# Sorting, expert and packed stages of a two-layer decoder: row scatter, first decode and normalisation in other places

## What was changed

Rope attention gets hooks that normalise tiles 0 to 11 in its slots and scatter them to DRAM; tiles 12 to 15, and the scatter of tile 11, follow at its end. ctx_t is split into its two parts during the ternary stage by GpSimd, through DRAM. The expert sublayer reloads sorted rows, loads the split ctx_t and the first packed group itself. It transposes each batch of rows ahead of the pairs that need it, runs the three second-expert pairs after twelve tiles, takes the statistics of those twelve tiles at once and scales them on ScalarE, and transposes the normalised batches 0 and 1 between pairs, 2 and 3 behind the last. The first packed group is decoded in twelve parts behind pairs 3 to 14.

```diff
+class NormSchedule:
+    def __init__(self, core, scope):
+        self.core, self.norm = core, RowNorm(core, scope)
+    def due(self, step, h, late):
+        b, k = divmod(Attention.HU * (step - 5) + h - late, 2 * Attention.HU)
+        return TB * b + k if 0 <= b < NB - 1 and k < TB else None
+    def norm_vector(self, dve, step, h):
+        t, ready = self.due(step, h, 0), self.due(step, h, TB)
+        if t is not None:
+            self.norm.take_stats(dve, t)
+        if ready is not None:
+            self.norm.scale_row(dve, ready)
+    def norm_scalar(self, act, step, h):
+        counted = self.due(step, h, 0)
+        if counted is not None and counted % TB == TB - 1:
+            self.norm.take_root(act, counted // TB)
+    def last_vector(self, dve):
+        for t in range(3 * TB, NT):
+            self.norm.take_stats(dve, t)
+        for t in range(3 * TB, NT):
+            self.norm.scale_row(dve, t)
...
+class SortRows(NormSchedule):
...
+    def scatter(self, pool, t):
+        pool.wait_ge(self.norm.done, t + 1)
+        pool.indirect_dma_start(self.sorted_x, bass.IndirectOffsetOnAxis(ap=self.core.place[:, t:t + 1], axis=0),
+                                self.core.x[:, t * D:(t + 1) * D], None).then_inc(self.core.rows_sorted, 16)
+    def gpsimd(self, pool, step, i, j):
+        t = self.due(step, 2 * i + j, TB + 1)
+        if t is not None:
+            self.scatter(pool, t)
+    def scalar_end(self, act):
+        self.norm.take_root(act, NB - 1)
+    def gpsimd_end(self, pool):
+        for t in range(3 * TB - 1, NT):
+            self.scatter(pool, t)
+        pool.wait_ge(self.core.rows_sorted, 16 * NT)
...
+class SideSplit:
...
+    def gpsimd(self, pool):
+        nc = self.core.nc
+        for i in range(len(self.pieces)):
+            hi, lo = self.part[i % 2]
+            pool.wait_ge(self.loaded[i % 2], 16 * (i // 2 + 1))
+            if i >= 2:
+                pool.wait_ge(self.stored[i % 2], 32 * (i // 2))
+            nc.gpsimd.tensor_copy(hi[:], self.raw[i % 2][:]).then_inc(self.hi_done, 1)
+            pool.wait_ge(self.hi_done, i + 1)
+            nc.gpsimd.tensor_tensor(lo[:], self.raw[i % 2][:], hi[:], ALU.subtract).then_inc(self.lo_done, 1)
...
+        side = SideSplit(core, scope, [(rows(ctx_t, c), *(rows(m, c) for m in ctx_t_parts)) for c in range(DC)])
...
-                  output_projection(core, cfg, wo, ot, bias_o), scope)
+                  output_projection(core, cfg, wo, ot, bias_o), scope, extra=SortRows(core, sorted_x, scope).hooks())
...
+class FirstGroup:
...
+    def vector(self, dve, n, part):
+        nc, at = self.core.nc, slice(n * PIECE, (n + 1) * PIECE)
+        q, scale, two14 = self.packed[:, at], self.scales[:, at], W_SCALE * 2.0 ** 14
+        if part == 0:
+            dve.wait_ge(self.loaded, 96)
+            if n:
+                dve.wait_ge(self.w_lo_done, 2 * n)
+            nc.vector.tensor_scalar(self.s_hi[:], scale, two14, None, ALU.mult).then_inc(self.scale_done, 1)
+            self.bits(0, q)
+            dve.wait_ge(self.scale_done, 2 * n + 1)
+            nc.vector.scalar_tensor_tensor(self.s_lo[:], scale, two14, self.s_hi[:], ALU.mult, ALU.subtract
+                                           ).then_inc(self.scale_done, 1)
+        if part == 1:
+            self.bits(1, q)
+            for e in range(2):
+                dve.wait_ge(self.bits_done, 4 * n + 2 * e + 2)
+                nc.vector.tensor_tensor(self.code[e][:], self.mag[e][:], self.sign[e][:], ALU.bitwise_or
+                                        ).then_inc(self.code_done, 1)
+        if part == 2:
+            dve.wait_ge(self.scale_done, 2 * n + 2)
+            for e in range(2):
+                dve.wait_ge(self.code_done, 2 * n + e + 1)
+                nc.vector.tensor_tensor(self.w[e][0][:, at], self.values(e), self.s_hi[:], ALU.mult
+                                        ).then_inc(self.w_hi_done, 1)
+    def gpsimd(self, pool, n):
+        at = slice(n * PIECE, (n + 1) * PIECE)
+        for e in range(2):
+            pool.wait_ge(self.w_hi_done, 2 * n + e + 1)
+            self.core.nc.gpsimd.tensor_tensor(self.w[e][1][:, at], self.values(e), self.s_lo[:], ALU.mult
+                                              ).then_inc(self.w_lo_done, 1)
...
+def expert_ffn(core, a, sorted_x, ctx_t_parts, first):
...
+    order = list(range(0, 3 * TB)) + list(range(NT, NT + E - 1)) + list(range(3 * TB, NT))
+    PAIRS, SPLITS_END = len(order), 3 * TB + E - 1
+    flip_before = {0: 0, TB: 1, 2 * TB: 2, 3 * TB: 3}
+    norm_flip_before = {SPLITS_END + 2: 0, SPLITS_END + 3: 1}
+    decode_at = {3 + k: divmod(k, FirstGroup.PARTS) for k in range(FirstGroup.PARTS * NB)}
...
-        split_from_dram(core, [(ctx_t, w[0], w[1])])
...
+        ranges = ((0, 3 * TB), (3 * TB, NT))
...
+            @block.sync
+            def _(sp):
+                def reload(b):
+                    sp.dma_start(x[:, b * TB * D:(b + 1) * TB * D].rearrange("p (t d) -> p t d", t=TB),
+                                 sorted_x[b * S:(b + 1) * S, :].rearrange("(t p) d -> p t d", p=P)).then_inc(reloaded[b], 16)
+                reload(0)
+                for tile, dram in zip(w, ctx_t_parts):
+                    sp.dma_start(tile[:].rearrange("p (c n) -> p c n", c=DC), features(dram)).then_inc(w_loaded, 16)
+                for b in range(1, NB):
+                    reload(b)
+                load_packed(sp, a, 0, first.packed, first.scales, first.loaded)
...
+                def flip(b, use, norm):
+                    if norm:
+                        pe.wait_ge(norm_done, TB * (b + 1))
+                    else:
+                        pe.wait_ge(reloaded[b], 16)
+                    for c in range(DC):
+                        bank = inner_bank[(use + c) % 4]
+                        if use + c >= 4:
+                            pe.wait_ge(bank_free, use + c - 3)
...
+                flips(0)
                 t, e = which(0)
+                pe.wait_ge(w_loaded, 32)
                 inner(0, t, e)
-                for n in range(PAIRS):
+                for p in range(PAIRS):
                     now = e
-                    if n + 1 < PAIRS:
-                        t, e = which(n + 1)
-                        inner(n + 1, t, e)
-                    outer(n, now)
+                    flips(p + 1)
+                    if p + 1 < PAIRS:
+                        t, e = which(p + 1)
+                        inner(p + 1, t, e)
+                    outer(p, now)
+                for k, b in enumerate((2, 3)):
+                    flip(b, last_use(k), True)
...
+                highs(0)
+                for p in range(PAIRS):
+                    act.wait_ge(inner_done, p + 1)
+                    if p >= 2:
+                        act.wait_ge(gu_done, p - 1)
+                    nc.scalar.activation(silu[p % 2][:], inner_bank[bank_use(p) % 4][:], ACT.Silu).then_inc(silu_done, 1)
+                    act.wait_ge(gu_done, p + 1)
+                    if p >= 2:
+                        act.wait_ge(y_done, p - 1)
+                    nc.scalar.copy(gu_part[0][p % 2][:], gu[p % 2][:]).then_inc(hi_done, 1)
+                    if p == SPLITS_END:
+                        root(0)
+                        act.wait_ge(shift_done, 1)
+                        scale_rows(range(0, 2 * TB))
+                    if p == SPLITS_END + 1:
+                        scale_rows(range(2 * TB, 3 * TB))
+                    highs(p + 1)
+                root(1)
+                act.wait_ge(shift_done, 2)
+                high(2, last_use(0))
+                scale_rows(range(3 * TB, NT))
+                high(3, last_use(1))
...
+                def take_stats(k, needed):
+                    lo, hi = ranges[k]
+                    dve.wait_ge(added, needed)
+                    for t in range(lo, hi):
+                        nc.vector.bn_stats(stats[:, 6 * t:6 * t + 6], x[:, t * D:(t + 1) * D]).then_inc(stats_done, 1)
+                    for t in range(lo, hi):
+                        dve.wait_ge(stats_done, t + 1)
+                        nc.vector.bn_aggr(mean_var[:, 2 * t:2 * t + 2], stats[:, 6 * t:6 * t + 6]).then_inc(mean_done, 1)
...
+                lows(0)
+                for p in range(PAIRS):
+                    dve.wait_ge(silu_done, p + 1)
+                    if p >= 2:
+                        dve.wait_ge(lo_done, p - 1)
+                    nc.vector.tensor_tensor(gu[p % 2][:], inner_bank[bank_use(p) % 4][:], silu[p % 2][:], ALU.mult
+                                            ).then_inc(gu_done, 1)
+                    dve.wait_ge(gu_done, p + 1)
+                    dve.sem_inc(bank_free, 1)
+                    if p == SPLITS_END:
+                        add(p - 1)
+                        take_stats(0, SPLITS_END)
+                        take_shift(0)
+                    lows(p + 1)
+                    if p >= 1 and p != SPLITS_END:
+                        add(p - 1)
```

(169 more changed lines are left out.)

128 lines of the change are left out of this document (90 added, 38 removed).

## The program it belongs to

```python
x = _layernorm(x + _L0_attn_ref(x, ...))        # causal attention
x = _layernorm(x + _L0_xattn_ref(x, ctx, ctx))  # cross attention
x = _layernorm(x + _L0_ffn_ref(x, ...))         # ternary feed-forward
x = _layernorm(x + _L1_attn_ref(x, ...))        # rope attention
x = _layernorm(x + _L1_xattn_ref(x, token_ids, ctx, ctx, ctx))   # experts
x = _layernorm(x + _L1_ffn_ref(x, ...))         # packed feed-forward, 4096 inner features
...
expert_ids = minimum(clip(token_ids, 0, 24999) // 6250, 3)
for e in range(4):
    g = silu(hidden @ Wg[e].T); u = hidden @ Wu[e].T        # Wg = Wu = Wd = ctx
    out = where(expert_ids == e, (g * u) @ Wd[e].T, out)
```

## Baseline

| | us |
|---|---|
| median of 3 runs | 2981.15 |
| the profiled execution, its own time | 2994.45 |
| its span in the profile | 2992.6 |
| PE, DVE, ACT, POOL busy | 2268.2, 1592.6, 940.5, 505.4 |
| norm after rope: statistics, aggregates, scaling of 16 tiles on DVE | 9.59, 1.15, 7.39 |
| the table load and the square root on ACT there | 1.28, 0.31 |
| one of its 16 scatters (POOL), start to start | 1.27 |
| one pair of the experts, product to product on DVE | 5.7 |
| one low part of a decoded piece on POOL (two per piece) | 1.81 |
| PE busy from 1621 to 1665.5 us, and from 1840 to 1880 us | 0.00, 0.24 |

### Profiler output for the unedited kernel

The page is one execution under the profiler, slowest core; times in us unless marked ns, Lnnn a source line. Parts: engine busy times, 40 slices in busy tenths (PEclk is TensorE's granted clock), DMA queues, the critical chain, the costliest instruction groups (busy, mean ns, idle before and its releaser), DMA issues. The chain is left out here.

```text
span 2992.6 us, 44439 instructions
## 1 busy us (share of the span) xinstructions
PE 2268.2 (76%) x15813; PEld 1193.0 (40%) x15813; DVE 1592.6 (53%) x2887; ACT 940.5 (31%) x1786; POOL 505.4 (17%) x431
## 2 busy tenths in 40 slices
PE   4788887499408973666675493699999999999994
PEld 2455554055304432333343362244444444444441
DVE  4566665588567766465566325444443534454423
ACT  2355546166335542243344221111111111111110
POOL 2111442321100000233233120100100110010002
PEclk9899987599659996777776696799999999999997
DMA  4332330532030002111110402101001010100001
GB/s 98 107 97 70 96 119 30 134 65 44 16 153 1 0 1 73 48 42 32 37 37 19 151 2 85 42 0 42 28 14 42 0 42 0 42 0 0 0 0 56
DMA packets 111743, 139.57 MB, mean 47 GB/s; under 512 B 28017, under 2 KB 79345, under 8 KB 110065
## 3 DMA queue, kind: packets, MB, share of 16 engines
q1 hardware_dynamic: 99312, 116.69, 13.0%
q10 hardware_dynamic: 9216, 12.59, 1.5%
q0 software_dynamic: 3072, 8.41, 0.7%
HBM read 106.46 MB, written 30.85 MB: 46 GB/s over the span
## 5 line engine op out<-in xcount | busy, mean ns | idle before, releaser
L979 PE MATMUL bank<-xt_hi,w 128*128 x2048 | 632.4, 386 | 95.9 <-POOL w L2042 95.9
L1969 DVE SCALAR_TENSOR_TENSOR inner<-bank,gelu 128x512 f32<-128x512 f32 x128 | 88.5, 691 | 595.2 <-PE bank L979 595.2
L979 PE MATMUL bank<-xt_lo,w 128*128 x1024 | 395.2, 386 | 0.0
L979 PEld LDWEIGHTS bank<-xt_hi,w 128*128 128x128 f16 x2048 | 203.2, 99 | 348.8 <-issue 114.8
L1906 PE MATMUL bank<-w,inner_part 128*128 128x512 f16 x1536 | 342.0, 379 | 0.0
L818 ACT ACTIVATE p_exp<-bank 128x512 f32<-128x512 f32 (+4 forms) x512 | 272.0, 531 | 211.2 <-PE bank L718 106.3
L876 DVE TENSOR_REDUCE top<-bank 128x1 f32<-128x512 f32 (+5 forms) x512 | 262.9, 543 | 103.4 <-PE bank L753 96.1
L1936 ACT ACTIVATE gelu<-bank 128x512 f32<-128x512 f32 x128 | 76.4, 597 | 692.0 <-PE bank L979 691.9
L943 POOL TENSOR_TENSOR p_lo<-p_exp,p_hi 128x512 f16<-128x512 f32 (+1 forms) x160 | 189.5, 1184 | 588.0 <-ACT p_hi L818 516.2
L818 ACT ACTIVATE p_hi<-bank 128x512 f16<-128x512 f32 (+4 forms) x512 | 274.5, 537 | 0.0
L2042 POOL TENSOR_TENSOR w<-code,s_lo 128x768 f16 x64 | 114.5, 1810 | 900.7 <-DVE w L2013 900.7
(11 more groups left out here) (220 smaller groups left out, 4050.7 us busy)
## 6 DMA issues: line engine op xcount, KB each, us to landing
q_stack<-qk_parts_hi SPq DMA_DIRECT2D x64, 128.0 KB, 2.3
qk_parts_hi<-qk_part SPq DMA_DIRECT2D x48, 128.0 KB, 1.9
qk_parts_lo<-qk_part SPq DMA_DIRECT2D x48, 128.0 KB, 1.8
raw<-in_x_t SPq DMA_DIRECT2D x16, 256.0 KB, 4.8
k_stack<-qk_parts_hi SPq DMA_DIRECT2D x32, 128.0 KB, 3.0
q_stack<-qk_parts_lo SPq DMA_DIRECT2D x32, 128.0 KB, 2.6
x<-in_x SPq DMA_DIRECT2D x4, 1024.0 KB, 7.6
raw<-in_ctx ACTq DMA_DIRECT2D x16, 256.0 KB, 2.9
```

The lines of the kernel that those rows point to most:

```text
L979: last = nc.tensor.matmul(out, lhs(a, c), rhs(b, c), start=(c == 0 and n == 0), stop=(c == chunks - 1 and n == 2 and not more))
L1969: nc.vector.scalar_tensor_tensor(inner[n % 2][:], core.psum[2 * (n % 2) + 1][:], H_SCALE / W_SCALE, gelu[n % 2][:], ALU.mult, ALU.mult).th ...
```

## Timing with the edit

Faster: a run takes 1.8% less time than it did.

The changed kernel takes 2925.63 us (median of 4 runs, 2921.26 to 2942.73) against 2980.54 us of the kernel before in the same runs; the ratio is 0.9823, with a 95% interval of 0.9802 to 0.9844. By the medians that is 54.9 us less, by the ratio 53 us (1.77% of 2980.54). The profiled execution took 2921.26 us, its span is 2919.5 us.

What follows compares the result with a forecast made beforehand. Between rope attention and the packed feed-forward, a chain of stages waiting on each other was taken as the bound, TensorE mostly idle. 38 + 16 + 51 - 31 - 12 - 2 = 60 us saved: 2,920 us, between 2,894 and 2,946.

Steps and rivals of the forecast that it cites:

- the norm: Behind the experts: normalise and transpose fall from 31 us after the last add to 15, saving 16 us.
- load and decode: Packed stage's start: decoding fits VectorE's idle time between pairs; 56 us to the first product shrink to 5, saving 51.
- The saving ahead of the experts: Between rope's last add and the first expert product: 84 us shrink to 45, a saving of about 38 us.
- The five megabytes of loads: Ahead of the first expert product: 5 MB of loads take 20 us at the packed load's rate.
- the rate that was named: For the loads ahead of the experts: the packed load's rate, 3 MB in 12.9 us.
- The cost between the pairs: In the expert pairs, 106 us before: exposed transposes and one stop add 31 us.
- The three transposes of incoming batches: In the expert pairs: three exposed transposes cost 5 us each.
- the stop for twelve tiles: In the expert pairs: VectorE's statistics of twelve tiles and ScalarE's scaling of eight cause one stop of about 16 us.
- The work in rope's slots: In rope attention: twelve normalised tiles, scatters and three square-root table changes cost 12 us of their 38 us of work.
- The strongest way to slower: In rope: GpSimd's queue delays p_lo 3 us in 24 slots; with longer pair stop, about 2,995 us; slower: 0.03.
- The side split in the ternary stage: In the ternary stage: splitting ctx_t on GpSimd and DMA costs 2 us.
- The clock at the start of the packed stage: At the packed stage's start: a few us more are saved if TensorE's clock stays up.

Runs made afterwards that it cites:

- the second traces of the two kernels: The changed kernel and the kernel before, each run again with nothing changed: 2933.84 us and 2986.49 us.

## Afterwards

### Why the prediction was right in its sum, and where its terms were off

The forecast was 2,920 us, from 2,894 to 2,946, and faster with a chance of 0.95. The kernel took 2925.63 us, 55 us less by the medians and 53 by the ratio, where 60 were forecast. The mechanism that carries the gain was right; that the sum came so close is in part luck, since two terms that came out better than forecast offset three that came out worse.

- **What carries it.** The main cause is that the first packed group is loaded and decoded while the expert products run. With only that put back to the start of the packed stage, the kernel took 2983.69 us, the time of the kernel before (ratio 1.0001), though the rest of the change was in place; the pairs were no shorter for it (147.3 against 147.5 us). The forecast had this term right: the stretch from the pairs' last add to the packed stage's first product on VectorE fell from 95 to 25.8 us, 69 us, where 16 for the norm and 51 for load and decode were forecast. With load and decode put back it was 80.1 us, so 54 us of the 69 are theirs and 15 the norm's.
- **The saving ahead of the experts** was forecast at 38 us (the terms of the forecast itself, 45 us left of 84, give 39) and measured at 44 to 47 (84.0 and 87.4 us from rope's last add to the first expert product on VectorE in two traces before, 39.9 to 40.2 after). The five megabytes of loads had been put at 20 us (21.5 by the rate that was named); they took 16.4 from issue to the first product, and the first pair 6.0 and not 8.
- **The cost between the pairs** was forecast at 31 us and measured at 42 (105.7 to 147.4). The three transposes of incoming batches took 5.9 to 6.4 us each, not 5, and the stop for twelve tiles 14.3, not 16; the step that failed is that the transposes of two normalised batches were left out, 9 us (5.8 and 3.2). TensorE had been busy for 104.13 of 105.80 us, so there was no idle time for them. In the kernel before, the 64 transposes of all four incoming batches ran in 10.8 us ahead of the pairs (1665.58 to 1676.34); in the changed one 48 of them cost 18 us between the pairs, while TensorE idled for 7.07 us ahead of the first product, waiting for ctx_t. No run put these transposes back ahead of the pairs.
- **The norm between the pairs loses.** It was forecast to break even, 16 us saved behind the pairs against one stop of 16. With this part undone the pairs took 124.1 us instead of 147.5 and the stretch behind them 42.8 instead of 25.8, 6 us in favour of undoing; the whole kernel took 2924.05 us against 2933.84 in the same runs, but the intervals overlap, so the loss is shown by the stretches of one trace each and not by the totals.
- **The work in rope's slots** was forecast to cost 12 us of its 38 and cost 14 to 17. TensorE's waits for VectorE in rope grew by 10 us, those for ScalarE by 2, and none ended with GpSimd. Putting the work behind rope made rope 13 us shorter and the stretch behind it 27.5 us longer; the kernel took 2944.14 us, 10 us more. The strongest way to slower, GpSimd's scatters holding up p_lo by 3 us in each of 24 slots, did not come.
- **The side split in the ternary stage** was forecast at 2 us. It cost 1 us or less in two traces and 12 to 13 us in three with the same code in that stage: VectorE's tensor_scalar operations were held up behind GpSimd's (0.48 us became 4.36), and TensorE's wait for their result grew from 3.4 to 14.2 us. The Trainium skill, "SBUF — State Buffer", section "Who interferes with whom", says that VectorE in a two-port mode, which tensor_scalar can enter, and GpSimd hold a shared pair of ports exclusively, so that the later one waits for the whole instruction. The trace agrees with the waiting, in both orders: behind GpSimd, VectorE's 0.48 us became 4.36, and behind VectorE, GpSimd's cast of 1.89 us became 2.53. In which mode the operations ran no run here shows. Done in the expert stage instead, the split cost 10.5 us there and the kernel's ratio was 0.9826, so this part gains nothing that shows.
- **The clock at the start of the packed stage** did not stay up; the forecast had hoped for a few us more if it did. TensorE was busy for 0.77 of the 6 us to 1828 us, then ran at a granted 0.50, the 1.2 GHz level, from 1828 to 1832 us, and at 1.00 from 1833 us on; the kernel before had likewise started this stage at 0.50 (1898 to 1902 us).

Between the second traces of the two kernels the measured terms are 47 + 69 - 42 - 14 - 13, 48 us by their unrounded values, of the 52 us between the spans; the rest, within half a us, is the first stretch, 4.5 us shorter there with the same work.

### What to carry to other kernels

Ask of each moved piece which engine's program it enters, and whether that engine is the one that is busy there: VectorE's 27 us of decode were free between products that had kept VectorE busy for 26.73 us and TensorE for 104.13 of 105.80, while transposes added to TensorE there cost their full length. A batch of statistics and scaling in one place stopped everything that waited for the next activation (20.0 us between two products instead of 5.7), so its saving behind has to be set against the whole stop. Work handed to an idle GpSimd can hold up VectorE, and whether it does can change from run to run: in these five traces a GpSimd start up to 0.2 us before VectorE's went with 12 us lost, and one 1.6 us behind it with none.

### What the runs showed of the hardware that was not expected

A VectorE tensor_scalar of 128x512 f32 took 0.48 us alone and 4.36 us beside a GpSimd subtract of 128x2048 that took 4.05 us; four of them in a row, each next to a GpSimd operation, turned 2.4 us (0.23 + 0.48 + 0.43 + 1.22) into 13.2. This made the ternary stage 418 or 431 us long with the same code. The first 780 to 799 us of the program also varied between runs, with work that none of these kernels changed; what causes that was not tried.
